# Score-ordered rows from the host, a one-pass rounding of z, and matmuls of zeros at the head of a two-layer graph kernel

### Which function is being tuned?

```python
def layernorm(x):
    return (x - mean(x)) / sqrt(var(x) + 1e-5)

def layer0(x, adj, W, b):
    return relu((adj @ x) @ W.T + b)

def layer1(x, adj, Wq, bq, Wk, bk, Wv, bv):
    q, k, v = x @ Wq.T + bq, x @ Wk.T + bk, x @ Wv.T + bv
    a = q @ k.T / sqrt(256) + adj + adj
    return softmax(a) @ v

x = layernorm(x + layer0(x, adj, W, b))
x = layernorm(x + layer1(x, adj, Wq, bq, Wk, bk, Wv, bv))
```

### What does the change do?

The host now lays out the first layer's rows (`adjT` in its columns of a tile, and the residual `x`) in score order, so that each tile of 128 rows comes out of the aggregation in score order, and `adj`'s columns, as keys, in the order that this gives. z therefore leaves PSUM in one pass of ScalarE that adds the bias and rounds the high part; the low part is taken by VectorE from PSUM, with the bias added in the same instruction (`z_raw` is gone). The row constants are in score order as they come, so the permuting matmul, its matrix and its load are gone. The residual of the second layer is still wanted in tile order, so its store by GpSimd writes the rows permuted. Apart from this, VectorE clears a small tile at the head and TensorE multiplies it six times before it waits for the first weights; the product goes into a bank that is overwritten later.

```diff
+            pe.wait_ge(warm_ready, 1)
+            for _ in range(6):
+                pe.matmul(t_bank[0][:, 0:2 * P], warm[:, 0:P], warm[:, P:3 * P], start=True, stop=True)
+
             pe.wait_ge(w0_ready, 1)
...
-            pe.wait_ge(c_summed, GROUPS)
-            pe.matmul(t_bank[1][:, SC:SC + TILES], to_score[:, :], c_raw[:, :], start=True, stop=True
-                      ).then_inc(c_moved, 1)
-
...
# ScalarE, z_hi
-
-                    act.activation(z_raw[:, half, :].rearrange("p (w i s) -> p s w i", w=GT, s=QUADS),
-                                   banks[half].rearrange("p (w s i) -> p s w i", w=GT, s=QUADS),
-                                   ACT.Identity, bias=bz_col[:, half:half + 1]).then_inc(z_biased, 1)
-                    act.wait_ge(z_biased, HALVES * g + half + 1)
-                    act.activation(z_stage[:, slot, HI, half], z_raw[:, half, :], ACT.Copy).then_inc(zv_hi, 1)
+                    act.activation(z_stage[:, slot, HI, half], banks[half], ACT.Identity,
+                                   bias=bz_col[:, half:half + 1]).then_inc(zv_hi, 1)
...
# VectorE
+            dve.memset(warm[:, :], 0.0).then_inc(warm_ready, 1)
             dve.wait_ge(w0_hi, 1)
...
-            def z_lo(i, slot):
+            def z_lo(i, slot, banks=s_bank):
                 g = 2 * i + slot
                 for half in range(HALVES):
                     dve.wait_ge(zv_hi, 4 * g + half + 1)
-                    lo_part(z_stage[:, slot, LO, half], z_raw[:, half, :], z_stage[:, slot, HI, half]
-                            ).then_inc(zv_ready, 1)
+                    dve.scalar_tensor_tensor(out=z_stage[:, slot, LO, half], in0=banks[half],
+                                             scalar=bz_col[:, half:half + 1],
+                                             in1=z_stage[:, slot, HI, half].bitcast(F32),
+                                             op0=ALU.add, op1=ALU.subtract).then_inc(zv_ready, 1)
...
-            dve.wait_ge(c_moved, 1)
-            dve.tensor_scalar(c_all[:, :], t_bank[1][:, SC:SC + TILES], c_const[:, :], None, ALU.add
+            dve.wait_ge(c_summed, GROUPS)
+            dve.tensor_scalar(c_all[:, :], c_raw[:, :], c_const[:, :], None, ALU.add
                               ).then_inc(c_ready, 1)
...
# GpSimd, keep_x1
-                pool.dma_start(x1b_dram[t], x1b[:, slot, :]).then_inc(x1b_stored[slot], 16)
+                pool.dma_start(x1b_dram[t].rearrange("(q i) d -> i q d", q=QUADS), x1b[:, slot, :]).then_inc(x1b_stored[slot], 16)
...
# host
+    def key_order(a):
+        return a.reshape(SC, WC, QUADS, S, -1).transpose(0, 2, 1, 3, 4).reshape(a.shape)
+
     x, adj = tile_order(x), tile_order(adj)
     adj_tiled = tile_order(adj.T).T
+    adj_keys = key_order(score_order(adj_tiled.T)).T
...
-        "x": np.ascontiguousarray(x.reshape(TILES, P, D)),
+        "x": np.ascontiguousarray(score_order(x)).reshape(TILES, P, D),
...
-            adj_tiled.reshape(TILES, P, AC, JA, P).transpose(0, 4, 2, 3, 1)).reshape(TILES, P, AC, ACW),
-        "adj": np.ascontiguousarray(bank_order(score_order(adj))).reshape(TILES, P, N),
+            score_order(adj_tiled).reshape(TILES, P, AC, JA, P).transpose(0, 4, 2, 3, 1)).reshape(TILES, P, AC, ACW),
+        "adj": np.ascontiguousarray(bank_order(score_order(adj_keys))).reshape(TILES, P, N),
```

More of the change, by code:

```diff
@@ L66, with two_layers @@
 AX_X = mybir.AxisListType.X
-def two_layers(nc, xT, x, adjT, adj, w0T, wq, wk, wvT, b0, bq, bk, bv, eye, to_tile_in,
-               to_score_in, out):
+def two_layers(nc, xT, x, adjT, adj, w0T, wq, wk, wvT, b0, bq, bk, bv, eye, to_tile_in, out):
     z_dram = nc.dram_tensor("z_scratch", (TILES, P, 2, HALVES, P), F32, kind="Internal").ap()
@@ L87, in two_layers @@
     pT_split = at("pT_split", [P, 4, 2, GT, P], F32R, R_SPLIT)
+    warm = at("warm", [P, 3 * P], F32, R_RHS)
     w0_split = at("w0_split", [P, 2, HALVES, D], F32R, R_Z)
@@ L91, in two_layers @@
     ident = at("ident", [P, P], F32, R_SPLIT)
-    to_score = at("to_score", [P, P], F32, R_SPLIT + KB // 2)
     u_all = at("u_all", [P, D], F32, R_SPLIT + KB)
@@ L101, in two_layers @@
     z_stage = at("z_stage", [P, 2, 2, HALVES, BANK], F32R, R_WORK + 8 * KB)
-    z_raw = at("z_raw", [P, HALVES, BANK], F32, R_WORK + 24 * KB)
     b0_all = at("b0_all", [P, D], F32, R_WORK + 36 * KB)
@@ L162, in two_layers @@
         o_bank = [psum(f"o_bank{i}")[:, :] for i in range(2)]
+        warm_ready = sem("warm_ready")
         w0_loaded = sem("w0_loaded")
@@ L200, in two_layers @@
         c_summed = sem("c_summed")
-        c_moved = sem("c_moved")
         c_ready = sem("c_ready")
         zv_product = sem("zv_product")
-        z_biased = sem("z_biased")
         zv_hi = sem("zv_hi")
@@ L297, in _ @@
             sp.dma_start(ident[:, :], eye).then_inc(order_loaded, 16)
-            sp.dma_start(to_score[:, :], to_score_in).then_inc(order_loaded, 16)
             with sp.Fori(1, TILES // 2) as i:
@@ L489, in _ @@
             aggregate(TILES - 1, 1, True, range(AC // 2))
-            pe.wait_ge(order_loaded, 32)
+            pe.wait_ge(order_loaded, 16)
             pe.wait_ge(w_ready, 3)
@@ L943, in _ @@
             group(GROUPS // 2 - 1, 0)
-            z_lo(GROUPS // 2 - 1, 1)
+            z_lo(GROUPS // 2 - 1, 1, o_bank)
             def add_adj(i, slot, c):
@@ L1306 @@
         "to_tile": to_tile,
-        "to_score": np.ascontiguousarray(to_tile.T),
     }
```

### What did one profiled run look like?

How to read it: one execution, slowest core, us unless ns; L and a number is a source line. 1 busy time by engine, 2 the same in 40 slices (tenths; PEclk the granted TensorE clock), 3 DMA queues, 4 the chain that set the end, 5 groups by cost and what they waited for, 6 DMA issues and landing times.

```text
span 1175.0 us, 23015 instructions
## 1 busy us (share of the span) xinstructions
PE 1153.3 (98%) x6266; PEld 998.4 (85%) x6266; DVE 852.2 (73%) x1641; ACT 497.3 (42%) x741; POOL 607.3 (52%) x1084
## 2 busy tenths in 40 slices
PE   7999999999999999999999999999999999999996
PEld 7888888888888888888888888888888888888885
DVE  6665575665665686878877877877877778778785
ACT  6534334333342474344343344344344344344342
POOL 0277777777777630344453444444444444444443
PEclk9999999999999999999999999999999999999999
DMA  8666666667666478988888788788888778788863
GB/s 268 220 213 232 226 216 230 218 220 232 216 222 209 153 223 226 230 217 223 210 220 212 203 221 215 200 218 218 205 214 218 208 211 215 211 210 215 212 175 82
DMA packets 153097, 249.34 MB, mean 212 GB/s; under 512 B 16560, under 2 KB 111664, under 8 KB 153072
## 3 DMA queue, kind: packets, MB, share of 16 engines
q1 hardware_dynamic: 148560, 236.71, 72.9%
q0 software_dynamic: 4512, 12.33, 3.2%
HBM read 160.89 MB, written 20.97 MB: 155 GB/s over the span
## 4 chain that ended last, share of the span: by engine, by line
PE 94%; DVE 2%; ACT 1%; DMA 1%; issue 1%; POOL 0%; SPq 0%; ACTq 0%; DVEq 0%; POOLq 0%
PE o_bank L476 20%; PE o_bank L584 19%; PE s_pair L413 11%; PE s_pair L414 11%; PE s_pair L415 11%; PE o_bank L479 10%; PE o_bank L589 10%; ACT z_raw L718 1%; DMA dealt<-scores 1%; DVE x1T_split L822 0%; PE t_bank L447 0%; PE t_bank L572 0%; SPq L365 0%; DMA x_raw<-in_xT 0%; ACT x1T_split L708 0%
## 5 line engine op out<-in xcount | busy, mean ns | idle before, releaser
L1227 POOL TENSOR_TENSOR pT_split<-pT,pT_split 128x512 fp32r<-128x512 f32 x125 | 162.4, 1299 | 334.2 <-ACT pT_split L760 333.4
L476 PE MATMUL o_bank<-rhs_split,a_split 128*128 128x512 f32 x1024 | 321.7, 395 | 0.0
L760 ACT ACTIVATE pT_split<-pT 128x512 fp32r<-128x512 f32 x250 | 144.5, 625 | 250.9 <-DVE pT L982 163.2
L584 PE MATMUL o_bank<-rhs_split,pT_split 128*128 128x512 f32 x1024 | 247.0, 392 | 0.0
L822 DVE TENSOR_TENSOR pT_split<-pT,pT_split 128x512 fp32r<-128x512 f32 x125 | 156.6, 1253 | 113.2 <-ACT pT_split L760 110.3
L479 PEld LDWEIGHTS o_bank<-rhs_split,a_split 128*128 128x128 f32 x1024 | 192.4, 188 | 45.5
L686 ACT ACTIVATE a_split<-a_raw 128x1024 fp32r<-128x1024 f32 x128 | 135.7, 1062 | 207.7 <-DMA a_raw<-in_adjT 167.8
L584 PEld LDWEIGHTS o_bank<-rhs_split,pT_split 128*128 128x128 f32 x1024 | 189.6, 188 | 37.8
L753 ACT ACTIVATE scores<-scores,exp_bias 128x1024 f32<-128x1024 f32 x128 | 146.2, 1144 | 158.7 <-DVE exp_bias L975 158.7
L479 PE MATMUL o_bank<-rhs_split,a_split 128*128 128x256 f32 x1024 | 201.2, 278 | 0.0
L413 PE MATMUL s_pair<-x1T_split,z_tile 128*128 128x512 f32 x512 | 200.1, 391 | 0.0
(11 more groups left out here) (113 smaller groups left out, 1104.7 us busy)
## 6 DMA issues: line engine op xcount, KB each, us to landing
a_raw<-in_adjT SPq DMA_DIRECT2D x128, 512.0 KB, 5.9
dealt<-scores SPq DMA_DIRECT2D x512, 128.0 KB, 3.4
adj_ring<-in_adj SPq DMA_DIRECT2D x126, 512.0 KB, 4.7
z_scratch<-z_stage SPq DMA_DIRECT2D x32, 256.0 KB, 3.3
z_tile<-z_scratch SPq DMA_DIRECT2D x32, 256.0 KB, 4.0
x_raw<-in_xT SPq DMA_DIRECT2D x8, 512.0 KB, 4.2
resid<-in_x SPq DMA_DIRECT2D x32, 128.0 KB, 2.2
x_scratch<-normed POOLq DMA_DIRECT2D x32, 128.0 KB, 2.2
```

The costliest lines, as they stand in the source:

```text
L476: pe.matmul(o_bank[slot][:, :], a_split[:, slot, c, HI, cols], rhs_split[:, jt, :, :], start=(jt == 0), stop=False)
L584: pe.matmul(o_bank[slot][:, :], pT_split[:, piece % 4, HI, k, :], rhs_split[:, piece * GT + k, :, :], start=(piece == 0 and k == 0), stop= ...
L1227: pool.tensor_tensor(pT_split[:, PP * c % 4, LO], turned[:, 0:GT], pT_split[:, PP * c % 4, HI].bitcast(F32), ALU.subtract).then_inc(pT_lo_ ...
```

### How long did it take before?

| what | value |
|---|---|
| time, median of 3 | 1178.26 us (1177.65 to 1178.27) |
| the profiled execution: time, span | 1176.71 us, 1175.0 us |
| TensorE matmul (PE) | 1153.3 us busy, 98% of the span |
| TensorE weight load (PEld) | 998.4 us, 85% |
| VectorE (DVE) | 852.2 us, 73% |
| ScalarE (ACT) | 497.3 us, 42% |
| GpSimd (POOL) | 607.3 us, 52% |
| chain that ended last | PE 94%, DVE 2%, ACT 1% (of these, `ACT z_raw L718` 1%) |
| DMA | mean 212 GB/s |

### Did it help?

Change in run time: -0.59%.

The changed kernel takes 1170.89 us (median of 5 runs, 1169.53 to 1171.73) against 1177.65 us (median of 5 runs, 1175.76 to 1178.27): a ratio of 0.9941, 95% interval 0.9929 to 0.9952, that is 6.8 us less. The profiled executions are 5.4 us of span apart (1175.0 and 1169.6 us).

The account below looks back on a forecast made before the run. The prediction took TensorE to bound the kernel, busy throughout aggregation and steady attention; savings of 1.6 (head), 3.4 (projections) and 0.2 us (dropped matmul) sum to 5.2 us, giving 1173.0 us, between 1171.0 and 1177.0.

Parts of the forecast that it names:

- the step that failed: Projections between the layers: TensorE's waits for the next group's split, 3.78 us idle in all, counted as 3.4 us saved.
- the 5.2 counted: Whole kernel: the summed saving, 1.6 us at the head, 3.4 in the projections, 0.2 for the dropped matmul.
- the head: First 18 matmuls, at about half the later rate after idling: zeros bring TensorE to full rate, 1.6 us counted.
- the mechanism: Projections: one direct ScalarE pass replaces two, freeing 2.4 us per group; VectorE's subtraction, now from PSUM, keeps its length.
- The dropped matmul: The small permuting matmul that the change drops: worth about 0.2 us.
- The rival: Aggregation: permuted store costs GpSimd 1.0 us more per tile, adding 7.4 us, time 1180.4 us; slower given 0.07.

### Why the direction was right and the size too small

**The main cause, as forecast in kind.** Almost all of the gain comes from the projections between the two layers: from the first transposes to the first score TensorE needs 55.08 us in place of 60.61, 5.53 us less, because it no longer waits for VectorE's split of the next group. The prediction named this wait and counted 3.4 us for it, 2.1 us too little. This is the step that failed. That the whole came to 5.4 us in the profiled execution, close to the 5.2 counted, is luck: the head, counted at 1.6 us, brought 0.12 there.

**How the term was mis-sized: idle time is not all the time lost.** The 3.4 us rested on 3.78 us in which TensorE was shown idle. A matmul's end in the profile is modelled, and lies behind the moment at which the next could have begun (below, 0.28 us long, but the next begins after 0.12); idle time counted from there leaves out this overlap, and the slower start behind a wait. In the kernel before, around one such wait:

```profile
436.25 0.28 PE L415 MATMUL s_pair<-w_split,x1T_split 128*128 128x256 f32 x1
436.94 0.47 PE L413 MATMUL s_pair<-x1T_split,w_split 128*128 128x512 f32 x1 [0.41 <-DVE x1T_split L822]
437.25 0.40 PE L414 MATMUL s_pair<-x1T_split,w_split 128*128 128x512 f32 x1
```

The same place in the kernel after, without a wait:

```profile
412.41 0.28 PE L411 MATMUL s_pair<-w_split,x1T_split 128*128 128x256 f32 x1
412.53 0.40 PE L409 MATMUL s_pair<-x1T_split,w_split 128*128 128x512 f32 x1
412.76 0.40 PE L410 MATMUL s_pair<-x1T_split,w_split 128*128 128x512 f32 x1
```

From start to start the wait cost 0.69 - 0.12 = 0.57 us, and the next matmul began 0.31 in place of 0.23 us later: 0.65 us lost, where the row shows 0.41 idle. Over the groups this makes the difference: the transposes of successive groups followed each other every 7.14 us before and every 6.50 us after, 0.64 us less. One more wait, which ended about where the modelled end of the matmul ahead of it lies, showed next to no idle time (0.02 us) and cost 0.25 us. The longest, shown as 1.77, cost 2.01. Counted in this way the seven waits of the stretch cost 0.25 + 2.01 + 5 x 0.65 = 5.5 us, which is the whole gain. The Trainium skill says in "Perfetto Trace Analysis", section "Tensor Engine Instruction (MATMUL, LD_WEIGHTS)", that the profiler estimates the end of a TensorE instruction; this trace agrees, with 0.41 us of idle time for 0.65 us lost.

**Only half of the mechanism was named.** The prediction laid the wait to ScalarE's two passes over z (1.18 and 0.63 us per half), and said that VectorE's subtraction would keep its length. In fact the subtraction was long before: the six of the 16 that ran beside GpSimd's product of 2.4 us took 2.19 to 2.46 us, the others 0.68 to 0.69, and with one of the two operands in PSUM all take 0.75 at most. At the longest wait of TensorE before, until 408.34 us, ScalarE had written its part of the split by 406.07, and VectorE's part stood behind the long subtraction:

```profile
405.13 2.46 DVE L822 TENSOR_TENSOR z_stage<-z_raw,z_stage 128x512 fp32r<-128x512 f32 x1 [1.07 <-ACT z_stage L722]
407.51 1.27 DVE L822 TENSOR_TENSOR x1T_split<-t_bank,x1T_split 128x512 f32 x2
```

```profile
404.63 2.40 POOL L1193 TENSOR_TENSOR c_product<-x_group,u_all 128x1024 f32<-128x1024 f32 x1
```

Runs separate the two. With two passes of ScalarE in order and the subtraction from PSUM, the stretch lasts 55.07 us; with nearly as much work of ScalarE but the subtraction from SBUF, 58.43 us, so the subtraction from PSUM is worth 3.4 us there. That GpSimd's product is what lengthens it is read from the overlaps; no run moved the product away. With the subtraction from PSUM and the permuting pass put back in front of the rounding one, it lasts 58.18 us, so the permutation is worth 3.1 us (1.18 us a pass against 0.69). The two overlap, 5.53 us together. A second pass of ScalarE, which the change also saves, is worth nothing as long as it runs in order and the subtraction reads PSUM: 55.07 against 55.08 us. Each of the two causes hid behind the other, since the split of the next group needs both ScalarE's and VectorE's work on z to be over. The Trainium skill says in "GPSIMD Engine Reference", section "Specifications", that GpSimd shares its SBUF interfaces with VectorE, with contention for VectorE instructions that have two SBUF inputs. The traces agree (0.69 us alone, up to 2.46 beside GpSimd, and 2.78 with ScalarE's two passes in order), and add that the same work with one operand in PSUM stays at 0.75 us.

**The head: right in mechanism, but something waited behind it.** The zeros make TensorE start the first products at nearly its full rate, as forecast: the last of them begins at 29.52 in place of 30.99 us. But the next step, the product of the weights, needs small constants that are loaded behind the first 2 MB of the adjacency matrix, and it waits for the last of them. Before:

```profile
30.99 0.28 PE L415 MATMUL s_pair<-w_split,xT_split 128*128 128x256 f32 x1
31.19 1.10 PE L447 MATMUL t_bank<-w_raw 128*128 128x256 f32 x4
```

After:

```profile
29.52 0.28 PE L411 MATMUL s_pair<-w_split,xT_split 128*128 128x256 f32 x1
31.07 1.10 PE L447 MATMUL t_bank<-w_raw 128*128 128x256 f32 x4 [1.27 <-DMA to_tile<-in_to_tile]
```

Of the 1.6 us counted, 0.12 were left in the profiled execution, and they aren't the zeros' either: the last constant landed at 31.06 us before and at 30.94 after, and the product began 0.13 us behind the landing in both. The prediction let the later stages shift as they are and passed over this wait, though the trace before had it: the load took 8.0 us from its issue at 23.1 us, and the product, which begins 0.12 us behind the last of the first products where it doesn't wait, began 0.20 us behind it. With the constants loaded ahead of the adjacency tile the product of the weights begins at 29.80 us with the zeros and at 31.05 without, and the times are 1170.03 and 1172.63 us: the zeros bring 1.25 us there.

**The dropped matmul and the store.** The permuting matmul was worth 0.27 us (0.2 counted). The rival, a dearer permuted store on GpSimd, did not come: the issue takes 0.560 in place of 0.542 us.

**What stays open.** The profiled executions are 5.4 us apart, the medians 6.8. Three other kernels with the same zeros and the same order of loads as the changed one begin the product of the weights at 30.24, 30.37 and 30.24 us, so the head may gain 0.8 us more in other executions than in the profiled one. The rest may be chance: the profiled executions took 1176.71 us before, 0.9 below the median, and 1171.26 after, 0.4 above it. Where those 1.3 us arise is not shown, since the timed executions have no trace. The changed kernel without the zeros took 1172.27 us, ratio 0.9950 (0.9936 to 0.9963), which does not separate it from the changed kernel.

### What carries over to other kernels?

Read what a wait costs TensorE from the starts of its matmuls, against the same place without a wait, not from its idle time. Before counting a wait as the work of the engine that the chain names, look at the maximum, not the median, of the other instructions that the waiting one stands behind: here removing either cause alone left more than half of the loss (3.1 and 3.4 of 5.5 us). When a stretch on the critical path is shortened, look up when the next step's other inputs land.

### What did the runs show of the hardware?

- The slow start of TensorE varies between executions: without the zeros, after standing idle to 6.29, 6.69 and 6.56 us, the first 18, 27 and 14 matmuls had a longer duration (mostly 0.41 against 0.28 us) in three profiles; with the zeros 2 or 3 did. The granted clock reads 1.00, its level of 2.4 GHz, in all of these windows, so that row doesn't show it; the durations and starts do.
- A subtraction of 128 x 512 elements with both operands in SBUF took 0.69 us alone and up to 2.78 us beside GpSimd's product of 2.4 us; with one operand in PSUM it took 0.74 to 0.75 us in all cases, beside that product too.
- A pass of ScalarE over 128 x 512 elements from PSUM to SBUF took 1.18 us with the columns permuted, in order 0.69.
